# A layer norm of a Mamba and expert kernel moves from ScalarE to VectorE, and GpSimd's order changes

**Profiler page.** The page is one execution under the profiler, slowest core; times in us unless marked ns, Lnnn a source line. Parts: engine busy times, 40 slices in busy tenths (PEclk is TensorE's granted clock), DMA queues, the critical chain, the costliest instruction groups (busy, mean ns, idle before and its releaser), DMA issues.

```text
span 759.8 us, 14803 instructions
## 1 busy us (share of the span) xinstructions
PE 690.8 (91%) x4946; PEld 569.8 (75%) x4946; DVE 520.9 (69%) x1397; ACT 431.3 (57%) x996; POOL 429.1 (56%) x504
## 2 busy tenths in 40 slices
PE   6788999999999999999998146999999999999993
PEld 4565777777777777777765036999999999999993
DVE  2769999999999999999995592444444444444442
ACT  2577888888888888888883102333343343333430
POOL 0056787788778778778784053344454444444422
PEclk9899999999999999999998556999999999999997
DMA  8563010010014000020004601010111101101100
GB/s 270 189 221 119 1 29 29 15 29 28 15 30 139 15 30 28 16 84 29 18 26 143 247 1 42 28 42 29 39 35 33 42 30 42 43 28 37 33 6 0
DMA packets 30667, 42.96 MB, mean 57 GB/s; under 512 B 4637, under 2 KB 25761, under 8 KB 30466
## 3 DMA queue, kind: packets, MB, share of 16 engines
q1 hardware_dynamic: 23186, 27.46, 10.9%
q0 software_dynamic: 3744, 9.31, 4.0%
q10 hardware_dynamic: 3664, 5.24, 2.1%
HBM read 33.61 MB, written 9.31 MB: 56 GB/s over the span
## 4 chain that ended last, share of the span: by engine, by line
PE 80%; DVE 5%; issue 2%; DMA 2%; POOL 1%; ACT 0%; POOLq 0%; DVEq 0%
PE bank L742 19%; PE bank L754 18%; PE bank L555 10%; PE bank L620 7%; PE bank L672 6%; PE bank L633 4%; PE bank L636 4%; PE bank L651 3%; PE bank L699 3%; PE bank L660 2%; PE bank L689 2%; PE bank L731 1%; DMA arena<-in_L_attn_u 1%; PE bank L666 1%; DVE one_pass L1142 1%
## 5 line engine op out<-in xcount | busy, mean ns | idle before, releaser
L990 DVE SCALAR_TENSOR_TENSOR arena<-bank,arena 128x128 f32<-128x128 f32 x576 | 154.4, 342 | 15.1 <-ACT arena L807 14.9
L742 PE MATMUL bank<-arena 128*128 128x128 f32 x1248 | 148.4, 277 | 0.3 <-issue 0.3
L742 PEld LDWEIGHTS bank<-arena 128*128 128x128 f32 x1248 | 145.1, 195 | 0.7 <-issue 0.6
L754 PE MATMUL bank<-arena 128*128 x624 | 141.0, 379 | 0.0
L444 POOL TENSOR_TENSOR one_pass<-arena 128x1024 fp32r<-128x1024 f32 x64 | 120.1, 1898 | 36.5 <-ACT arena L792 36.5
L915 ACT ACTIVATE arena<-bank,arena 128x128 f32<-128x128 f32 x312 | 89.2, 369 | 85.2 <-PE bank L742 85.2
L754 PEld LDWEIGHTS bank<-arena 128*128 128x128 f32 x624 | 115.6, 190 | 14.1
L555 PEld LDWEIGHTS bank<-arena 128*128 128x128 f32 x768 | 94.5, 195 | 18.2 <-issue 14.9
L555 PE MATMUL bank<-arena 128*128 128x131 f32 x768 | 95.3, 281 | 3.2 <-DVE arena L990 3.2
L1187 DVE TENSOR_TENSOR arena<-bank,arena 128x256 f32<-128x256 f32 x39 | 16.6, 425 | 117.3 <-PE bank L754 117.3
L503 POOL TENSOR_SCALAR arena<-arena 128x1 f32<-128x1 f32 x39 | 8.9, 229 | 137.8 <-DVE arena L1196 137.8
(11 more groups left out here) (171 smaller groups left out, 1172.2 us busy)
## 6 DMA issues: line engine op xcount, KB each, us to landing
arena<-in_L_ffn_W SPq DMA_DIRECT2D x11, 1024.0 KB, 5.7
arena<-in_L_ffn_W ACTq DMA_DIRECT2D x5, 1024.0 KB, 8.8
arena<-in_L_attn_u SPq DMA_DIRECT2D x16, 256.0 KB, 5.7
arena<-in_L_attn_u SPq DMA_DIRECT2D x32, 128.0 KB, 2.1
x_rows<-arena SPq DMA_DIRECT2D x32, 128.0 KB, 1.7
arena<-in_L_attn_in_proj_w SPq DMA_DIRECT2D x1, 1280.0 KB, 9.7
arena<-in_L_ffn_b SPq DMA_DIRECT2D x1, 1024.0 KB, 4.7
arena<-x_rows,arena POOLq DMA_INDIRECT x39, 3.3
```

Source lines behind the costliest of these rows:

```text
L742: mm = pe.matmul(bank[(1, 6)[p] + m // 4][:, (m % 4) * P:(m % 4 + 1) * P], w1_cur[p][:, k, m * P:(m + 1) * P], xgT[p][:, k, :], start=(k = ...
L754: mm = pe.matmul(bank[3 + p][:, 0:D], hT[p][:, k, :], w2_sb[:, bass.ds(e, 1), k, :] .rearrange("p o d -> p (o d)"), start=(k == 0), stop=( ...
L990: dve.scalar_tensor_tensor(out=cv[p][:, m, :], in0=conv_in(m, k, P), scalar=cw_sb[:, m, k:k + 1], in1=cv[p][:, m, :], op0=ALU.mult, op1=AL ...
```

**Old kernel.**

| what | value |
|---|---|
| median of 3 runs | 761.61 us (760.06 to 762.34) |
| the profiled execution's own time | 761.61 us |
| span of the profiled execution | 759.8 us |
| PE (TensorE) busy | 690.8 us, 91% |
| DVE (VectorE) busy | 520.9 us, 69% |
| ACT (ScalarE) busy | 431.3 us, 57% |
| POOL (GpSimd) busy | 429.1 us, 56% |
| one step of the chunk loop (L867 starts at 251.84 and again at 263.15) | 11.31 us |
| the chain that ended last | PE 80%, DVE 5%, DMA 2%, issue 2%, POOL 1% |

**Computes.**

```python
x = _layernorm(x + mamba(x))       # in_proj, conv of 4 taps, SiLU, scan with 8 heads
                                   # of 64 and state 128, gate, RMS norm, out_proj
x = _layernorm(x + experts(x))     # p_max * expert[argmax(softmax(x @ Wr))](x)

def _layernorm(x, axis=-1, eps=1e-05):
    m = jnp.mean(x, axis=axis, keepdims=True)
    v = jnp.var(x, axis=axis, keepdims=True)
    return (x - m) / jnp.sqrt(v + eps)
```

**Modification.** The layer norm's last step for chunk t-5 is done by VectorE as `(u - mean) * rstd`, behind the first nine taps of the step, where before ScalarE did it as `u * rstd + shift`. GpSimd no longer makes `shift`. GpSimd's product `sdec` (the decayed state) moves in its list from the head of the step to behind the two `ub` products. The waits for the output's last scatters go from SyncE to GpSimd.

```diff
@@ sync @@
-            for q in range(4):
-                sp.wait_ge(g_out[q], 16 * len(range(q, BLOCKS, 4)))
@@ gpsimd step @@
-                c, p = t - 2, par
-                if on(c):
-
-                    wait(pool, q_s, c - 1)
-                    pool.tensor_tensor(sdec[p], state[p], heads(cd_all, c), ALU.mult).then_inc(q_sd, 1)
                 c, p = t - 1, 1 - par
...
                         pool.tensor_tensor(ub[part], heads(values_, c, P), masks[:, M_LE, :].unsqueeze(1)
                                            .broadcast_to([P, NH, P]), ALU.mult).then_inc(q_ub, 1)
+                c, p = t - 2, par
+                if on(c):
+
+                    wait(pool, q_s, c - 1)
+                    pool.tensor_tensor(sdec[p], state[p], heads(cd_all, c), ALU.mult).then_inc(q_sd, 1)
...
-                    wait(pool, q_rstd, 3 * c + 1)
+                    wait(pool, q_rstd, 2 * c + 1)
                     pool.tensor_tensor(rstd[:, c:c + 1], rstd[:, c:c + 1], half_neg[:, 0:1], ALU.pow
                                        ).then_inc(q_rstd, 1)
-                    wait(pool, q_rstd, 3 * c + 2)
-                    pool.tensor_scalar(shift[:, c:c + 1], mv[:, c, 0:1], rstd[:, c:c + 1], -1.0, ALU.mult, ALU.mult
-                                       ).then_inc(q_rstd, 1)
@@ gpsimd, behind the last block @@
+            for q in range(4):
+                pool.wait_ge(g_out[q], 16 * len(range(q, BLOCKS, 4)))
@@ scalar step @@
-                c, p = t - 5, 1 - par
-                if on(c):
-
-                    wait(act, q_rstd, 3 * c + 3)
-                    act.activation(u_res[p], u_res[p], ACT.Identity, bias=shift[:, c:c + 1],
-                                   scale=rstd[:, c:c + 1]).then_inc(q_x1, 1)
@@ vector step @@
                 if on(t):
                     taps(t, par, 0)
+                c, p = t - 5, 1 - par
+                if on(c):
+
+                    wait(dve, q_rstd, 2 * c + 2)
+                    dve.tensor_scalar(u_res[p], u_res[p], mv[:, c, 0:1], rstd[:, c:c + 1], ALU.subtract,
+                                      ALU.mult).then_inc(q_x1, 1)
```

More of the change, by code:

```diff
@@ L152, in build @@
         rstd = carve(NC)
-        shift = carve(NC)
         s_wr = carve(NE)
```

**Estimate beforehand.** The prediction took TensorE to bound the chunk loop, with VectorE about level after the change. From 761.6 us it added 1 us in the loop, subtracted 1 us after it, and put 761.9 us, range 758.8 to 765.2 us.

**Effect.** The kernel now needs 0.81% more time.

The changed kernel took 767.4 us (median of 6 runs, 766.27 to 768.53), the kernel before on the same chip 761.18 us. The ratio is 1.0081, with a 95% interval of 1.0064 to 1.0097: slower by 0.8%, or 6.2 us. The profiled execution took 767.71 us, with a span of 765.9 us.

The account below looks back on a forecast made before the run.

Parts of the forecast that it names:

- TensorE bounds the loop, VectorE is close behind: Chunk loop: TensorE has no idle time, 90.00 of 90.00 us; VectorE is busy 86.48 us, idle 0.44 us a step.
- The norm costs VectorE 0.34 to 0.42 us a step: Chunk loop: the moved normalization takes 0.415 us on VectorE, as in the expert stage, perhaps 0.34 us when overlapping neighbours.
- It fills the idle 0.44 us a step: Chunk loop: the norm fits VectorE's idle time almost exactly; growth 0 to 0.08 us a step, some 1 us over 31 steps.
- The prediction's rival: Chunk loop: VectorE becomes the limit, 0.15 us a step, about 765.5 us; slower by over 0.3% was given chance 0.24.
- GpSimd's reordered product has about 1 us to spare: Chunk loop: GpSimd's product, moved later in its list, was claimed to have about 1 us to spare.
- After the loop 1 us is saved: After the loop: shift removed, cheaper norm, one handoff less, about 0.5 us each ahead of and behind u's last load.
- the weights would start earlier: After the loop: weight loads beside u's last load also start earlier, so that load need not be quicker; no size given.
- The final waits moved to GpSimd change nothing: Program end: waiting for the last scatters on GpSimd instead of SyncE was claimed to change nothing.
- The sum: Whole kernel: 761.6 + 1 for the loop - 1 after it, put at 761.9 us.

**Why the prediction was wrong.**

The prediction was 761.9 us, no change within 0.3%, with a range up to 765.2 us. Measured were 767.4 us against 761.18 us, slower by 0.8%.

The main cause, shown by a run: moving the norm to VectorE put its 0.32 us (from its start to the next instruction's) into a loop of waits that runs over two steps and three engines and had almost no slack. TensorE's transposes of y release ScalarE's copy, SiLU, table load and first taps; these release VectorE's taps, the norm, the mask products, more taps and the product xdt; and xdt frees the PSUM bank for TensorE's state product, which stands ahead of the next step's transposes. Before the change this loop took 22.62 us, where two of TensorE's steps took 22.68 us (11.34 us a step; the 11.31 us that the prediction used was one of the shorter steps); after it the loop took 22.97 us, so 11.49 us a step. The chunk loop ended 4.16 us later. With xdt made ahead of the last nine taps, the norm staying on VectorE with the same cost, the step was 11.33 us and the chunk loop ended 0.12 us earlier than before the change. VectorE did more in the same time there, 88.44 of 90 us against 87.58 us in the changed kernel, and TensorE was busy for the full 90.00 us: too much work for VectorE was not the cause.

Point by point:

- **TensorE bounds the loop, VectorE is close behind.** Right for the kernel before: 90.00 of 90.00 us for TensorE, 86.48 us for VectorE.
- **The norm costs VectorE 0.34 to 0.42 us a step.** Right in size: 430 ns in the mean, 0.32 us from its start to the next instruction's.
- **It fills the idle 0.44 us a step, so the growth is 0 to 0.08 us a step and some 1 us in all.** This is the step that failed most. It compared sums of busy time and took idle time for slack. The idle time lay at the head of VectorE's step, where the taps wait for ScalarE, and nothing can be moved into it that stands behind those taps: the norm stood between them and the product xdt, on a path with 0.06 us of slack in two steps. VectorE was never full (87.58 of 90 us). The growth was 0.15 us a step in the middle of the loop, about half the norm's 0.32 us, since the loop spans two steps. The prediction's rival, VectorE as the limit with 0.15 us a step and 765.5 us, had the size of this term right by luck, since it named VectorE's work as the cause.
- **GpSimd's reordered product has about 1 us to spare.** Right for the loop: with the norm back on ScalarE and the product in its new place, the loop was 0.40 us longer and the kernel took 763.58 us, with most of the loss at the end of the program. In the changed kernel the product ended 1.2 us before VectorE's state update that needs it began.
- **After the loop 1 us is saved, half ahead of the last load of u and half behind it.** Behind the load it was right: the routing stretch was 0.54 us shorter (about 0.5 us was forecast). Ahead of it, the stretch from TensorE's last chunk to the residual that needs this load was 2.15 us longer. The store of chunk 29, which frees the buffer for the load, did go out 0.54 us earlier against TensorE's last chunk (8.11 us behind it instead of 8.65). But the norm on ScalarE had also held that engine back: without it ScalarE issued 4 MB of expert weights 8.01 us behind TensorE's last chunk instead of 9.31 us, 0.10 us ahead of the store instead of 0.66 us behind it, and the store took 4.51 us instead of 2.23 us. With the weights issued behind the store again, it took 2.86 us and that stretch was 2.58 us shorter; of this 1.65 us is the store and 0.93 us the load behind it. That kernel took 766.71 us, too close to 767.4 us to call by the times alone; the same edit in the kernel with the norm behind xdt took it from 778.02 us to 774.84 us. The prediction saw that the weights would start earlier and did not follow that to the store.
- **The final waits moved to GpSimd change nothing.** Wrong by 1.5 us: from the last scatter's issue to the end of the span it was 9.2 us instead of 7.7 us, and 7.8 us once the wait was back on SyncE. All six traces with the wait on GpSimd have 13.04 to 13.10 us behind the start of the last block's sum, both with it on SyncE 11.58 and 11.65 us.
- **The sum.** Its terms, 761.6 + 1 - 1, give 761.6 us; for the 0.3 us up to 761.9 us the prediction gives no reason, and they decide nothing here.

With the xdt product ahead of the taps, the weights behind the store and the final wait on SyncE, the kernel took 760.67 us with the norm on VectorE, a ratio of 0.9993 (0.9974 to 1.0012) to the kernel before. In the profiles the loop, the stretch behind it and the end account for 4.16, 2.15 and 1.47 us of loss. Why the expert stage varies by up to 1.15 us between kernels was not looked into.

**What to carry to other kernels.**

Idle time on the engine that takes over work is slack only if the work can be done while the engine would wait anyway. Here it came behind the wait; the norm ahead of the first taps, inside the wait, was not run. Follow the waits from the new instruction around until they come back to it, over two steps where buffers alternate, and compare that length with the bounding engine's. Whatever leaves an engine's list also stops delaying what stands behind it there, so look for the transfers that this engine issues next and whom they will meet.

**What the runs showed of the hardware.**

- The same tensor_scalar of 128x256 took 403 to 406 ns (minimum and median) in its place between the taps and the mask, where GpSimd was mostly idle; one of the 32 met a GpSimd product of 128x512 and took 1124 ns. Behind xdt, where it met GpSimd's products of 128x1024, it took 408 to 1649 ns, with a mean of 999 ns. Placing it some 5 us later in VectorE's step took the kernel from 767.4 us to 778.02 us.
- A store of 128 KB took 2.23 and 2.25 us (two kernels) when it was issued 0.66 us ahead of four weight transfers of 1 MB each in another queue, 2.81 to 2.86 us (three kernels) when about 0.1 us ahead of them, and 4.51, 4.70 and 5.40 us (three kernels) when 0.10 us behind the first.
- Ending the program with a wait on GpSimd instead of SyncE cost 1.5 us. What fills that time the traces do not show.
